# Counting equal destinations ahead of each edge: one VectorE operation per tile in place of a VectorE mask and ScalarE sums

## What was changed

The product of `same` with the mask `earlier` (VectorE, once per pair) and ScalarE's two summing copies per pair are gone. VectorE makes each tile's count in one instruction: it compares the destinations anew, multiplies with the mask and accumulates along the row; its element output goes to `count_tmp`, which nobody reads. `same` itself is still made, for TensorE. The load of the next `dst_ring` slot now waits for the counts, since they too read that slot.

```diff
@@ sync engine
-                    wait_from(sp, same_ready, (g.n - 1) * 2)
+                    wait_from(sp, before_ready, (g.n - 1) * 2)
                     sp.dma_start(dst_ring[:, g.slot(2), :],
@@ ScalarE, step
-                k = at - 3
-                if k.within(PAIRS):
-
-                    act.wait_ge(same_before_ready, k.n + 1)
-                    for t in range(2):
-                        blocks = same_span(2 * k.odd + t)
-                        last = nc.scalar.activation(count_tmp[:, k.quad.slot(2), blocks, :],
-                                                    same_before[:, k.quad.slot(2), blocks, :], ACT.Copy,
-                                                    accum_out=before[:, k.slot(4), t:t + 1])
-                    last.then_inc(before_ready, 1)
@@ VectorE, step
                 k = at - 2
                 if k.within(PAIRS):
-                    dve.wait_ge(same_ready, k.n + 1)
-                    blocks = slice(same_span(2 * k.odd).start, same_span(2 * k.odd + 1).stop)
-                    nc.vector.tensor_tensor(same_before[:, k.quad.slot(2), blocks, :].rearrange("p a b -> p (a b)"),
-                                            same[:, k.quad.slot(2), blocks, :].rearrange("p a b -> p (a b)"),
-                                            earlier[:, blocks, :].rearrange("p a b -> p (a b)"),
-                                            ALU.mult).then_inc(same_before_ready, 1)
+                    g = k.quad
+                    for t in range(2):
+                        blocks = same_span(2 * k.odd + t)
+                        last = nc.vector.scalar_tensor_tensor(out=count_tmp[:, g.slot(2), blocks, :].rearrange("p a b -> p (a b)"),
+                                                              in0=dst_ring[:, g.slot(2), 0:(2 * k.odd + t + 1) * P],
+                                                              scalar=dst_slot[:, bass.ds(k.n * 2 + t, 1)],
+                                                              in1=earlier[:, blocks, :].rearrange("p a b -> p (a b)"),
+                                                              op0=ALU.is_equal, op1=ALU.mult,
+                                                              accum_out=before[:, k.slot(4), t:t + 1])
+                    last.then_inc(before_ready, 1)
```

## What the kernel has to compute

```python
def edge_nn(x, W, b):
    h = jax.nn.relu(x @ W.T + b)
    return jax.nn.relu(h @ W.T + b)

h = jnp.maximum(_layernorm(x, axis=-1), 0.0)
S = h[src]                                    # 50000 x 256, gathered
msgs = jnp.zeros_like(S)
for r in range(2):
    msgs = jnp.where((rel == r)[:, None], edge_nn(S, W_rel[r], b_rel[r]), msgs)
agg = jax.ops.segment_sum(msgs, dst, num_segments=n_nodes)
gates = agg @ W_ih.T + b_ih + b_hh
i, f, g, o = jnp.split(gates, 4, axis=-1)
c = jax.nn.sigmoid(i) * jnp.tanh(g)
hn = jax.nn.sigmoid(o) * jnp.tanh(c)
y = jax.nn.relu(hn @ W1.T + b1)
y = jax.nn.relu(y @ W2.T + b2)
return x + (y @ W3.T + b3)
```

## Where the time went without the edit

| what | value |
|---|---|
| time, median of 3 runs | 2547.57 us (2546.15 to 2549.01) |
| the profiled execution: time / span | 2545.77 us / 2544.1 us |
| PE busy | 2205.6 us (87%) |
| VectorE (DVE) busy | 1851.9 us (73%) |
| ScalarE (ACT) busy | 1653.8 us (65%) |
| GpSimd (POOL) busy | 1125.7 us (44%), nearly all of it in the edge stage |
| granted TensorE clock, mean | 0.961 |

### Its profile

One profiled execution on the slowest core, in us unless ns is written; L12 is line 12 of the kernel. 1 busy time (PEld: TensorE's weight loads), 2 busy tenths in 40 slices (PEclk: granted clock), 3 DMA queues, 4 the chain that ended last, 5 costly groups with the idle time before them and its releaser, 6 DMA issues.

```text
span 2544.1 us, 50650 instructions
## 1 busy us (share of the span) xinstructions
PE 2205.6 (87%) x14435; PEld 1439.4 (57%) x14436; DVE 1851.9 (73%) x4659; ACT 1653.8 (65%) x3695; POOL 1125.7 (44%) x909
## 2 busy tenths in 40 slices
PE   5458897888978889777778399999999999999997
PEld 2346676666866668666666155555545554555553
DVE  7347776777767778666666288888888888888886
ACT  5447776777867778666666266666666666666663
POOL 0338888888888888888887200000000000000000
PEclk9779999999999999999999699999999999999998
DMA  9975555555555556555555478888888878888886
GB/s 355 372 245 101 101 108 103 101 100 103 105 103 103 101 100 110 103 102 103 102 104 90 91 163 191 190 194 188 189 190 192 193 186 191 190 193 188 190 191 149
DMA packets 382327, 392.62 MB, mean 154 GB/s; under 512 B 259333, under 2 KB 312853, under 8 KB 376087
## 3 DMA queue, kind: packets, MB, share of 16 engines
q0 software_dynamic: 90912, 156.30, 36.1%
q1 hardware_dynamic: 288803, 234.97, 32.6%
q10 hardware_dynamic: 2516, 0.14, 0.1%
HBM read 183.79 MB, written 155.92 MB: 134 GB/s over the span
## 4 chain that ended last, share of the span: by engine, by line
PE 59%; POOL 14%; issue 12%; DMA 7%; ACT 6%; DVE 1%; SPq 0%; POOLq 0%; ACTq 0%; DVEq 0%
PE bank L1170 30%; POOL agg L577 9%; PE bank L1182 5%; PE bank L1200 5%; POOL xg L589 5%; DMA agg<-zeros 4%; PE bank L1138 4%; PE bank L1105 4%; PE bank L1042 3%; PE bank L1190 2%; PE bank L1121 2%; PE bank L1089 2%; ACT xn L676 2%; ACT hot_tile L626 2%; DMA xg<-in_x,src_ring 1%
## 5 line engine op out<-in xcount | busy, mean ns | idle before, releaser
L1170 PE MATMUL bank<-a_hi,ihT 128*128 128x512 f16 x2352 | 701.8, 380 | 39.7 <-DMA a_lo<-row_lo 39.7
L577 POOL DMA_INDIRECT agg<-summed,scatter_idx x400 | 645.4, 1614 | 183.6 <-issue 115.8
L600 POOL DMA_DIRECT2D y<-in_x x98 | 84.0, 857 | 1022.9 <-DVE y L975 1001.2
L589 POOL DMA_INDIRECT xg<-in_x,src_ring x400 | 394.9, 987 | 201.9 <-issue 120.1
L1170 PE MATMUL bank<-a_lo,ihT 128*128 128x512 f16 x1176 | 446.9, 380 | 0.0
L1170 PEld LDWEIGHTS bank<-a_hi,ihT 128*128 128x128 f16 x2352 | 230.4, 98 | 318.6 <-issue 42.2
L1138 PE MATMUL bank<-m_hi,same 128*128 128x256 f16 x1000 | 245.3, 289 | 118.0 <-DVE m_lo L868 118.0
L1121 PE MATMUL bank<-relT,h_hi 128*128 x1600 | 317.6, 273 | 0.0
L659 ACT ACTIVATE count_tmp<-same_before 128x128 f16<-128x128 f16 (+3 forms) x400 | 183.9, 466 | 199.9 <-DVE same_before L931 199.6
L925 DVE BATCH_NORM_STATS2 stats<-xg 128x6 f32<-128x256 f32 x400 | 149.6, 416 | 223.7 <-DMA xg<-in_x,src_ring 223.7
L1105 PE MATMUL bank<-s_hi,relT 128*128 128x256 f16 x1600 | 292.1, 278 | 0.0
(11 more groups left out here) (138 smaller groups left out, 4882.9 us busy)
## 6 DMA issues: line engine op xcount, KB each, us to landing
agg<-zeros SPq DMA_DIRECT2D x24, 2112.0 KB, 10.5
agg_in<-agg SPq DMA_DIRECT2D x98, 512.0 KB, 4.6
y<-in_x POOLq DMA_DIRECT2D x98, 512.0 KB, 8.1
out<-y SPq DMA_DIRECT2D x98, 512.0 KB, 7.9
dst_ring<-dst_rows SPq DMA_DIRECT2D x100, 256.0 KB, 3.4
xg<-in_x,src_ring POOLq DMA_INDIRECT x400
agg<-summed,scatter_idx POOLq DMA_INDIRECT x400
src_ring<-src_slot SPq DMA_DIRECT2D x200, 1.0 KB, 2.6
```

The costliest lines, as they stand in the source:

```text
L577: nc.gpsimd.indirect_dma_start(out=agg[:, :], out_offset=bass.IndirectOffsetOnAxis(ap=scatter_idx[:, e.slot(8), t % 2:t % 2 + 1], axis=0), ...
L589: nc.gpsimd.indirect_dma_start(out=xg[:, k.slot(8), t, :], out_offset=None, in_=x[:, :], in_offset=bass.IndirectOffsetOnAxis(ap=src_ring[: ...
L1170: last = nc.tensor.matmul(N_C[c % 3][:, :], lhs, rhs, start=i == 0, stop=i == len(todo) - 1)
```

## Measured

Change in run time: +0.26%.

The changed kernel takes 2553.0 us (median of 13 runs, 2549.55 to 2555.72) against 2546.15 us (median of 13 runs, 2541.86 to 2549.01) of the kernel before. The ratio is 1.0026, 95% interval 1.0018 to 1.0035: slower by about 7 us.

What follows compares the result with a forecast made beforehand. GpSimd was taken to set the edge stage's pace; VectorE and ScalarE load changes summed to zero, and an estimated 5 to 10 us might return through GpSimd's descriptor writing. Forecast 2542 us, range 2529 to 2553.

Steps and rivals of the forecast that it cites:

- GpSimd bounds the edge stage: Edge stage: GpSimd does 126 and 125 instructions in 162 us per 200 us stretch, though VectorE's and ScalarE's busy times differ.
- VectorE would gain 0.75 to 1.55 us per quad: VectorE, edge stage: net added work, some 12 to 24 us per 200 us stretch, reaching 165 to 177 where fullest.
- neither engine's load is on the path: VectorE and ScalarE, edge stage: VectorE stays under the 200 us stretch and ScalarE is relieved, so neither sets the pace.
- The two terms behind the upper end, 2.5 us: VectorE per quad: four counting operations at most about 1.7 us by columns, plus accumulator reads priced like ScalarE's 198 ns.
- the longer hold of dst_ring costs nothing: Load of dst_ring: holding the slot longer is free, since its slot is loaded about a quad ahead.
- the one on GpSimd: GpSimd's descriptor writing: if fast VectorE passes hold it up, about 0.1 us per quad returns, 5 to 10 us over 100.
- the wrong sign: GpSimd's descriptor writing: forecast as a gain, 5 to 10 us saved over 100 quads.
- the sum for the two engines' loads, zero: VectorE and ScalarE, edge stage: all their load changes are off the path, so they add nothing to the time.
- The strongest way to the other side: Steps with block preparation: VectorE falls behind GpSimd, 0.3 us on 75 steps, about 2565 us; no separate chance given.
- the chance of 0.13 for slower: Whole kernel: chance of slower by over 0.2%, beside 0.46 for faster by over 0.2% and 0.41 for within 0.2%.

## Review

### Why the prediction was wrong

The main cause: GpSimd's indirect DMA instructions set the pace of the edge stage, and one that begins while VectorE runs an instruction with two SBUF tensor inputs is held until about that one's end. The count reads dst_ring and the mask, both in SBUF, for 2.16 us per quad, where the mask product read two SBUF tensors for 0.95 us. With the count's first input moved to PSUM, and the same operation, columns and duration (745 against 747 ns at 512 columns), the kernel took 2534.39 us against 2553.84 (both with the counts made and not used), and the busy time of GpSimd's indirect DMAs fell from 1049.2 to 1028.8 us.

Point by point:

- That GpSimd bounds the edge stage was right. Its idle time before the indirect DMAs was 385.5 us before and 385.0 us after, and the last scatter begins 10.4 us later for 10.9 us more of its own busy time.
- That VectorE would gain 0.75 to 1.55 us per quad and ScalarE be relieved, and that neither engine's load is on the path, was right. The instructions' durations grew by 1.54 us per quad (2.49 against 0.95) and VectorE's busy time by 1.02 us, 102 us in all; with that load kept but one input in PSUM the kernel was 11.5 us faster than the kernel before. The two terms behind the upper end, 2.5 us, were both off and made up for each other: the four passes took 2.16 us where at most 1.7 was priced by columns (one of 128 columns took 334 ns), and the accumulator read 82 ns where 198 was priced. That the sum came out is luck.
- That the longer hold of dst_ring costs nothing was right: that wait alone, put into the kernel before, left it at 2545.68 us, ratio 0.9999 (0.9990 to 1.0007).
- The step that failed is the one on GpSimd. The prediction saw a scatter of 1.76 us beside the mask product and rightly suspected the product. But it laid the hold to the product's speed of 1.5 columns per ns, so that a slower scalar-tensor-tensor would be harmless and 5 to 10 us would come back. What the product and the count share is not speed but two inputs in SBUF. The prediction had no row of a GpSimd instruction beside a scalar-tensor-tensor with both inputs there: those that the kernel before has (m_lo and h_lo, beside which GpSimd's instructions take 0.01 us more on average) read their first input from PSUM. The new one reads both from SBUF and runs 2.16 us per quad. So the term had the wrong sign. Taking as excess what a GpSimd instruction takes above the undisturbed length of its place in the quad, 20.0 us of it stand under the counts, where 12.8 us stood under the product, 7.2 us worse. And the sum for the two engines' loads, zero, left out this second path by which VectorE reaches GpSimd.
- Its size. GpSimd meets the count hardly more often than it met the product (121 instructions against 113), but loses more at each, 0.17 us against 0.11, as a count of 384 or 512 columns has longer to run. Longer passes that fall between GpSimd's starts cost nothing, so 2.3 times the pass cost 1.6 times the excess.
- A second cause, seen in the traces but isolated by no run. Another 3.6 us of the growth stand against other VectorE work (17.0 against 13.4 us). 3.0 us of it are the scatters that were already running when the comparison that makes same began, 0.5 to 0.7 us after their start: 26 of them with 3.9 us of excess in the changed kernel, 6 with 0.9 us before. That comparison reads one SBUF tensor, so the rule of two inputs does not cover it. It was there before the change; what changed is how often it falls at that point of a scatter. The length of the counts alone does not settle that: with one input in PSUM and counts as long there were only 4 such scatters. Why there are more in the changed kernel stays open.
- The strongest way to the other side was given as VectorE falling behind in the steps with block preparation, 2565 us. The time went to that side, but not in that way: GpSimd did not wait longer.
- The range ended at 2553, where the median came to lie; the chance of 0.13 for slower was too low for a kernel whose pacing engine had been seen to stretch beside VectorE's instructions.

What the Trainium skill says of this: the page "SBUF — State Buffer", section "Who interferes with whom", states that a VectorE instruction with two SBUF inputs contends with a GpSimd instruction that reads SBUF, because the second input comes through the read interface they share, and that one with at most one SBUF input outside the two-port modes does not. These runs agree: 18.4 us of excess under 121 meetings with two SBUF inputs, 0.3 us under 106 meetings with one (both with the counts not used). Whether the comparison that makes same, which has one SBUF input and lengthened scatters by 0.15 us, ran in one of those modes is shown by no run here. Its section "SBUF: two separate sides" calls the pair a lock that the first to start keeps for its whole instruction. For a count that starts first the traces agree: a gather took 0.40 us longer beside a count with 0.53 us left to run. For a GpSimd instruction that starts first they do not: 67 counts of 512 columns ran wholly inside one in the changed kernel and took 747 ns in the median, as the others did. That it is the read of the indices (scatter_idx, src_ring) that is held is a reading of that page and not shown here by itself.

### What to carry to other kernels

When GpSimd issues indirect DMAs back to back, its instructions' own durations are part of the path: compare their mean with their minimum and look at what VectorE runs when the long ones start. Count, for each VectorE instruction, the tensor inputs that it takes from SBUF, and try to leave one, or to move the work to another engine. One input is no guarantee: a tensor-scalar with one SBUF tensor also stood beside lengthened scatters here. A fused VectorE instruction that replaces a short two-input pass with longer ones can slow a kernel in which VectorE has time to spare.

### What the hardware showed beyond what was expected

- A scalar-tensor-tensor with an accumulator output takes two instructions on VectorE, 747 ns for 512 columns and 82 ns for the accumulator read; ScalarE's accumulator read took 198 ns.
- The place of the first input, PSUM or SBUF, does not change VectorE's own time (745 and 747 ns for 512 columns), while it changes GpSimd's by 20.4 us over the kernel.
- A GpSimd instruction that had begun before the count was not lengthened by it. In the kernel with the counts made but not used a scatter begins at 268.93 us and a count of 384 columns 0.06 us later, running for 0.60 us; the scatter takes 1.56 us, its undisturbed length. In the changed kernel 12 GpSimd instructions are joined by a count, and by no other such VectorE instruction, within 0.12 us of their start, and none has over 0.02 us of excess. With the count and the product it is the order of the starts that decides (a lead of the count of less than 0.08 us did not count), and what GpSimd pays is the time that the running one has left, less about 0.12 us.
- The comparison that makes same behaves otherwise: 26 scatters of the changed kernel that had begun 0.5 to 0.7 us before it took about 0.15 us longer each. The comparison grew as well: that of 384 columns took 0.52 to 0.68 us there, where its median over the kernel is 0.41 us.
